# Attention, gate and residual on eight cores: SP's first loads wait for the first twelve token tiles, one Q tile moves up, and the last output block is made in two halves

## The chip, the cores and the metric

The kernel runs on all 8 cores of one Trainium2 chip. Each core computes 1024 of the 8192 tokens, and no core waits for another. The metric is the device time of the slowest core, in microseconds (us). Engines are called PE (matrix multiply), PEld (its weight load), DVE (vector), ACT (scalar), POOL (GpSimd) and SP (sync, which here only starts DMAs).

## The reference

```python
xn = layernorm(x)                              # x: 1 x 8192 x 2048, viewed as tokens of 2048
q, k, v = xn @ Wq.T, xn @ Wk.T, xn @ Wv.T      # 16 heads of 128
scores = 30 * tanh(q k^T / sqrt(128) / 30)     # causal, and only the last 1024 keys
attn = softmax(scores) v
s = attn @ Wo.T
g = silu(xn @ binarized(Wffn).T + bias)        # binarized: sign(w) * mean(|w|) of the row
x = x + s * g
```

## The kernel before

Each core gets a slab of 2048 tokens: its own 1024 and the 1024 ahead of them, called the halo here, which only supply keys and values. A token tile is 128 tokens by 2048 features, f32, 1 MB. Tiles 0 to 7 are the core's own tokens, tiles 8 to 15 the halo (`x_row`).

**The opening.** Token tile t goes through five engines. Its DMA is issued by POOL (L235) into a ring of six buffers `xbuf`. DVE takes the statistics (L554 to L560). POOL computes the reciprocal root (L248), then writes the normalized tile `xn_tm` in two halves (L254), and issues the load of tile t+6 once that is done. PE transposes it, eight blocks for each half (L345), and ACT copies the result into `xn_fm` (L491), the feature-major activations. In between PE makes the projections of head pair 0. There are 20 of them, T = 0 to 19, each 128x512 in one of two PSUM banks `pr_ps`: K tiles (L353), V tiles (L363) and Q tiles (L372). ACT copies each out of PSUM (L516, L519, L523). `block0(T)` says which tile stands at T, and `follow0(T)` which token tile is transposed behind it: tiles 2 and 3 behind T = 0, and tile T+3 behind T = 1 to 12. The order was V V K K V V K K, then four Q tiles, then V V K K twice for the halo. A V tile covers two token tiles and waits for their copies by ACT (`S["xev"]`).

**What each queue holds.** POOL's DMA queue holds, in this order: tiles 0 and 1, the first V weights, tiles 2 and 3, the first K weights, tiles 4, 5, 6 and 7, the first Q weights, tiles 8, 9 and so on. A weight load reads 2 MB of f32 and leaves 1 MB of bf16. SP issues a 256 KB bias load (L171) and a 512 KB piece of the FFN weight into `nat` (L180) as its first two instructions. The next piece waits for `abs_row`, which DVE counts up when it has summed the piece before it (L573). The first sum stands behind the fourth K tile of head pair 1. The bias is first read by POOL ahead of the FFN stage.

**The middle.** For head pairs 1 to 7 PE makes 20 projection tiles each, interleaved with scores and values of the pair before. The FFN stage (L465) has 32 blocks, and then comes the output projection.

**The end.** 32 output blocks of 128x512 are made from 16 matmuls each (L478), in alternating banks. For each block DVE multiplies by the gate (`om`, L673), adds the residual (`out_st`, L678), and SP stores it (L221). The program ends when the last stores have landed.

Waits are semaphores written by hand, and each engine's instructions run in the order in which they are written.

Of the kernel before, what the change touches and what calls it, by code (L numbers as in the profile page):

```python
# [38 lines left out]
def build_nc():  # L39
# [77 lines left out]
        return 192 + n  # L117


    def block0(T):  # L120
        if 8 <= T < 12:
            return None, T - 8
        return ((T if T < 8 else T - 4) // 4), T % 4


    def follow0(T):
        if T == 0:
            return (2, 3)
        return (T + 3,) if T <= 12 else ()


    def w_k(g):
# [35 lines left out]
        return (t * 128 + 1024) % SLAB  # L168

    def prog_sync(e):  # L170
        e.dma_start(out=bias0[:], in_=biasb[:, 0:512]).then_inc(R["bias_ld"][0], 16)  # L171
        def alpha_load(ob):
            row = means[32 * ob:32 * ob + 32].rearrange("p b -> (p b)")
            e.dma_start(out=alpha[ob][:], in_=row.partition_broadcast(128)).then_inc(R["alpha_ld"][ob], 16)

        def nat_load(k):

            if k >= 1:
                e.wait_ge(S["abs_row"], k)
            e.dma_start(out=nat[:], in_=wfr.rearrange("(p b) d -> b p d", b=16)[  # L180
                k // 2, :, (k % 2) * 1024:(k % 2) * 1024 + 1024]).then_inc(R["nat_ld"][0], 16)

        for U in range(32):
            if U < 28:

                k = 5 * (U // 4) + (0 if U % 4 == 0 else U % 4 + 1)
                if k < 32:
                    nat_load(k)
                if U % 4 == 0 and k + 1 < 32:
                    nat_load(k + 1)  # L190
            e.wait_ge(S["norm_done"], U + 1)
# [12 lines left out]
            if U == 27:

                for ob in range(1, 4):
                    alpha_load(ob)
                for ob in range(1, 4):
                    e.dma_start(out=bias_sb[:, ob - 1], in_=biasb[:, ob * 512:ob * 512 + 512]).then_inc(
                        R["bias_ld"][ob], 16)  # L210
        def xr_load(n):
            ob, tc = n // 8, n % 8
            e.dma_start(out=xr[:, n % NXR], in_=xs[1024 + tc * 128:1024 + tc * 128 + 128,
                                                   ob * 512:ob * 512 + 512]).then_inc(R["xr_ld"][n % NXR], 16)

        for n in range(NXR):
            xr_load(n)
        for n in range(32):
            ob, tc = n // 8, n % 8
            e.wait_ge(S["out_done"], n + 1)  # L220
            e.dma_start(out=y[tc * 128:tc * 128 + 128, ob * 512:ob * 512 + 512],  # L221
                        in_=out_st[n % NY][:]).then_inc(R["y_st"][n % NY], 16)
            if n + NXR < 32:
                xr_load(n + NXR)
        for i in range(NY):
            e.wait_ge(R["y_st"][i], 16 * ((32 - i + NY - 1) // NY))

    def prog_gpsimd(e):
        def load(n, src):
# [91 lines left out]
    def prog_tensor(e):  # L321
# [103 lines left out]
        for T in range(20):  # L425
            if T == 0:
                e.wait_ge(R["w_ld"][w_v(0) % NW], w_val(w_v(0)))
            if T == 2:
                e.wait_ge(R["w_ld"][w_k(0) % NW], w_val(w_k(0)))
            if T == 8:  # L430
                e.wait_ge(R["w_ld"][w_q(0) % NW], w_val(w_q(0)))
            a, i = block0(T)
            if a is None:
                q_tile(0, T, i % 2, i // 2)
            elif i < 2:

                e.wait_ge(S["xev"], 8 * a + 4 * i + 4)
                v_tile(0, T, 2 * ((a + 2) % 4) + i)
            else:
                k_tile(0, T, i - 2, (a + 2) % 4)  # L440
            for t in follow0(T):
                x_transpose(t)
        for g in range(1, NG):
# [23 lines left out]
                m.then_inc(S["proj_mm"], 1)  # L467
                attention(7, 8 * ob + tc)
        e.wait_ge(S["o_tr"], 16 * 32)
        for n in range(32):  # L470
            ob, tc = n // 8, n % 8
            T = T_out(n)
            bank_free(T)
            if tc == 0:
                for half in range(2):
                    e.wait_ge(R["w_ld"][w_o(ob, half) % NW], w_val(w_o(ob, half)))
            for dk in range(16):
                m = e.matmul(pr_ps[:, T % 2], o_fm[:, dk, tc * 128:tc * 128 + 128],  # L478
                             w_half(w_o(ob, dk // 8))[:, dk % 8], start=(dk == 0), stop=(dk == 15))
            m.then_inc(S["proj_mm"], 1)  # L480

    def prog_scalar(e):
# [27 lines left out]
            x_evict(t)  # L510
        for T in range(20):
            e.wait_ge(S["proj_mm"], T + 1)
            a, i = block0(T)
            if a is None:
                oc, qb = i % 2, i // 2
                e.copy(q_fm[0][:, oc, qb * 512:qb * 512 + 512], pr_ps[:, T % 2]).then_inc(S["ev_act"], 1)  # L516
            elif i < 2:
                j = 2 * ((a + 2) % 4) + i
                e.copy(v_aug[0][:, 2 * j:2 * j + 2, :, 0:128],  # L519
                       pr_ps[:, T % 2].rearrange("p (c h d) -> p c h d", c=2, h=2)).then_inc(S["ev_act"], 1)  # L520
            else:
                nb = (a + 2) % 4
                e.copy(k_fm[0][:, i - 2, nb * 512:nb * 512 + 512], pr_ps[:, T % 2]).then_inc(S["ev_act"], 1)  # L523
            for t in follow0(T):
                x_evict(t)
                if t == 8:

                    e.dma_start(out=tri[:], in_=trih).then_inc(S["const_ld"], 16)
                    e.dma_start(out=vcol_sb[:], in_=vcol).then_inc(S["const_ld"], 16)
# [19 lines left out]
    def prog_vector(e):  # L549
# [113 lines left out]
                if ob < 3 and tc in (3, 6):  # L663
                    signs(ob + 1, tc // 6)
        gate(31)
        for n in range(32):
            ob, tc = n // 8, n % 8
            T = T_out(n)
            e.wait_ge(S["proj_mm"], T + 1)
            e.wait_ge(S["z_done"], n + 1)  # L670
            if n >= 2:
                e.wait_ge(S["out_done"], n - 1)
            e.tensor_tensor(om[:, n % 2], pr_ps[:, T % 2], zview(tc, ob), ALU.mult).then_inc(S["ev_dve"], 1)  # L673
            e.wait_ge(R["xr_ld"][n % NXR], 16 * (n // NXR + 1))
            if n >= NY:
                e.wait_ge(R["y_st"][n % NY], 16 * (n // NY))
            e.wait_ge(S["ev_dve"], T - 19)
            e.tensor_tensor(out_st[n % NY][:], om[:, n % 2], xr[:, n % NXR], ALU.add).then_inc(S["out_done"], 1)  # L678

    with contextlib.ExitStack() as stack:  # L680
        S = {name: stack.enter_context(nc.semaphore(name)) for name in SEMS}
# [55 lines left out]
```

## Time and profile before

| what | value |
|---|---|
| device time, median of 3 runs | 960.98 us (960.9 to 961.58) |
| the profiled execution: its time | 960.75 us |
| its span, slowest core (core 3) | 959.2 us |
| spans of the 8 cores | 957.4 to 959.2 us |
| busy share PE, PEld, DVE, ACT, POOL | 97%, 60%, 36%, 37%, 13% |
| chain that ended last: PE, DMA | 94%, 3% |
| granted clock of TensorE, mean of core 3 | 0.988 |

The span runs from the first to the last instruction of a core. The profiled execution's own time is 1.55 us more than its span. PE is busy nearly everywhere: in the profile's 40 slices of 24 us its digits are 9, apart from the first two (5 and 7) and the last (7). A reader who looks for time to take away therefore looks at the first 75 us and at the last 5 us.

### The profile page before, as it was taken

Reading aid. Unit: us, or ns where it says so; the run is one execution under the profiler, and the core shown is the slowest. Engines: PE = TensorE matmul, PEld = TensorE weight load, DVE = VectorE, ACT = ScalarE, POOL = GpSimd, SP = SyncE. Lnnn points to the kernel's source line nnn. Section 1 sums busy time; section 2 is a strip of 40 time slices with the busy share of each in tenths; the row PEclk is TensorE's granted clock in tenths of the full one; section 3 lists DMA queues with packets and bytes.
Section 4 is the critical chain, followed back from the end, with each engine's and each line's share of the span. In section 5 each row is a group of like instructions: output and inputs, shape, how many; then the busy total and the mean of one; then the engine's idle time right before and its main releaser. Section 6 shows DMA issues by size and latency. Waiting matters only on the chain.

```text
span 959.2 us, 16272 instructions; the slowest of 8 cores (957.4 to 959.2 us)
## 1 busy us (share of the span) xinstructions
PE 935.0 (97%) x6428; PEld 572.0 (60%) x6428; DVE 346.2 (36%) x747; ACT 355.3 (37%) x374; POOL 127.5 (13%) x145
## 2 busy tenths in 40 slices
PE   5799999999999999999999999999999999999997
PEld 2566647755865785586568558756854554444443
DVE  2673023323332333333333323332424455344443
ACT  1355144435434442444354354434426562100000
POOL 4576000000000000000000000000003343510000
PEclk7799999999999999999999999999999999999999
DMA  8996094261434316144441625333044627569972
GB/s 231 270 319 140 1 153 74 55 117 48 74 72 94 73 37 114 48 94 72 77 89 29 107 59 100 69 76 63 17 78 99 96 33 159 88 101 225 231 201 77
DMA packets 41098, 99.72 MB, mean 104 GB/s; under 512 B 20416, under 2 KB 20544, under 8 KB 33856
## 3 DMA queue, kind: packets, MB, share of 16 engines
q0 software_dynamic: 8064, 58.72, 32.8%
q1 hardware_dynamic: 32528, 39.86, 16.2%
q8 instruction: 52, 0.85, 0.4%
q14 instruction: 22, 0.18, 0.1%
q10 hardware_dynamic: 432, 0.10, 0.0%
HBM read 128.03 MB, written 8.40 MB: 142 GB/s over the span
## 4 chain that ended last, share of the span: by engine, by line
PE 94%; DMA 3%; DVE 1%; POOL 1%; issue 0%; ACT 0%; DVEq 0%; POOLq 0%; ACTq 0%
PE pr_ps L353 23%; PE pr_ps L363 23%; PE pr_ps L478 12%; PE pr_ps L372 12%; PE pr_ps L465 11%; PE o_ps L407 7%; PE s_ps L392 5%; DMA xbuf<-xs 3%; PE s_ps L395 1%; PE s_ps L345 1%; DVE stats L554 0%; POOL xn_tm L254 0%; POOL xbuf L235 0%; DVE wring L580 0%; ACT xn_fm L491 0%
## 5 line engine op out<-in xcount | busy, mean ns | idle before, releaser
L500 ACT ACTIVATE s_ps<-s_ps 128x1024 f32<-128x1024 f32 x144 | 145.2, 1008 | 350.5 <-PE s_ps L392 206.4
L363 PE MATMUL pr_ps<-wring,xn_fm 128*128 128x256 bf16 x2048 | 238.3, 276 | 4.4 <-ACT xn_fm L491 4.4
L353 PE MATMUL pr_ps<-xn_fm,wring 128*128 128x512 bf16 x1024 | 231.0, 379 | 0.0
L363 PEld LDWEIGHTS pr_ps<-wring,xn_fm 128*128 128x128 bf16 x2048 | 201.5, 99 | 36.9 <-issue 4.9
L353 PEld LDWEIGHTS pr_ps<-xn_fm,wring 128*128 128x128 bf16 x1024 | 99.2, 98 | 111.6
L506 ACT ACTIVATE ebuf<-s_ps 128x1024 bf16<-128x1024 f32 x144 | 147.5, 1024 | 21.5 <-ACT s_ps L500 1.3
L372 PE MATMUL pr_ps<-xn_fm,wring 128*128 128x512 bf16 x512 | 114.6, 379 | 0.0
L465 PE MATMUL pr_ps<-wring,xn_fm 128*128 128x512 bf16 x512 | 113.9, 379 | 0.5 <-DVE wring L580 0.5
L478 PE MATMUL pr_ps<-wring,o_fm 128*128 128x512 bf16 x512 | 110.7, 379 | 0.0
L622 DVE CAST k_fm<-pr_ps 128x512 bf16<-128x512 f32 x56 | 38.7, 692 | 177.1 <-PE pr_ps L353 177.1
L625 DVE CAST v_aug<-pr_ps 128x512 bf16<-128x512 f32 x56 | 38.7, 692 | 144.8 <-PE pr_ps L363 144.8
L478 PEld LDWEIGHTS pr_ps<-wring,o_fm 128*128 128x128 bf16 x512 | 50.1, 98 | 60.4
L465 PEld LDWEIGHTS pr_ps<-wring,xn_fm 128*128 128x128 bf16 x512 | 49.8, 98 | 58.7 <-issue 0.9
L372 PEld LDWEIGHTS pr_ps<-xn_fm,wring 128*128 128x128 bf16 x512 | 49.6, 98 | 57.8
L392 PE MATMUL s_ps<-q_fm,k_fm 128*128 128x512 bf16 (+3 forms) x288 | 80.7, 344 | 0.0
L407 PEld LDWEIGHTS o_ps<-v_aug,ebuf 128*128 128x128 bf16 x1152 | 68.0, 97 | 6.7 <-issue 0.3
L407 PE MATMUL o_ps<-v_aug,ebuf 128*128 128x129 bf16 x1152 | 70.6, 219 | 0.0
L554 DVE BATCH_NORM_STATS2 stats<-xbuf 128x6 f32<-128x512 f32 x64 | 39.6, 681 | 30.4 <-DMA xbuf<-xs 29.9
L673 DVE TENSOR_TENSOR om<-pr_ps,xn_fm 128x512 f32<-128x512 f32 x32 | 22.1, 692 | 60.5 <-PE pr_ps L478 60.5
L629 DVE CAST q_fm<-pr_ps 128x512 bf16<-128x512 f32 x28 | 19.4, 692 | 66.7 <-PE pr_ps L372 66.7
L659 DVE TENSOR_TENSOR ubuf<-pr_ps,alpha 128x512 f32<-128x512 f32 x32 | 22.1, 691 | 59.0 <-PE pr_ps L465 58.9
L296 POOL TENSOR_TENSOR ubuf<-ubuf,bias_sb 128x512 f32<-128x512 f32 x24 | 35.9, 1497 | 54.0 <-DVE ubuf L659 54.0
(46 smaller groups left out, 446.8 us busy)
## 6 DMA issues: line engine op xcount, KB each, us to landing
nat<-wfr SPq DMA_DIRECT2D x32, 512.0 KB, 5.8
xbuf<-xs POOLq DMA_DIRECT2D x16, 1024.0 KB, 19.5
wring<-wv POOLq DMA_DIRECT2D x8, 1024.0 KB, 10.5
wring<-wk POOLq DMA_DIRECT2D x8, 1024.0 KB, 10.4
wring<-wq POOLq DMA_DIRECT2D x8, 1024.0 KB, 10.8
wring<-wf POOLq DMA_DIRECT2D x8, 1024.0 KB, 10.1
wring<-wo POOLq DMA_DIRECT2D x8, 1024.0 KB, 14.9
xr<-xs SPq DMA_DIRECT2D x32, 256.0 KB, 9.6
```

The costliest lines, as they stand in the source:

```text
L353: m = e.matmul(pr_ps[:, T % 2], w[:, dk, oc * 128:oc * 128 + 128], xn_fm[:, dk, nb * 512:nb * 512 + 512], start=(dk == 0), stop=(dk == 15))
L363: m = e.matmul(pr_ps[:, T % 2, c * 256:c * 256 + 256], xn_fm[:, dk, rows:rows + 128], w[:, dk], start=(dk == 0), stop=(dk == 15))
L372: m = e.matmul(pr_ps[:, T % 2], w[:, dk, oc * 128:oc * 128 + 128], xn_fm[:, dk, 1024 + nb * 512:1024 + nb * 512 + 512], start=(dk == 0), s ...
L392: m = e.matmul(bank[:, 0:cut], k_fm[p][:, h, (kc + s) * 128:(kc + s + 1) * 128], q_fm[p][:, h, q0:q0 + cut], start=True, stop=True)
L407: m = e.matmul(o_ps[:, j, 0:129], ebuf[:, 9 * qB + slot_of(c), j * 128:j * 128 + 128], v_aug[p][:, 4 * qB + c, h, 0:129], start=(c == j), ...
L465: m = e.matmul(pr_ps[:, T % 2], xn_fm[:, dk, 1024 + tc * 128:1024 + tc * 128 + 128], w_half(w_f(ob, dk // 8))[:, dk % 8], start=(dk == 0), ...
L478: m = e.matmul(pr_ps[:, T % 2], o_fm[:, dk, tc * 128:tc * 128 + 128], w_half(w_o(ob, dk // 8))[:, dk % 8], start=(dk == 0), stop=(dk == 15))
L500: e.activation(s_ps[:, b:b + 2], s_ps[:, b:b + 2], AF.Tanh, scale=float(SCALE / CAP)).then_inc(S["tanh_done"], 1)
L506: e.activation(ebuf[:, 2 * k:2 * k + 2], s_ps[:, b:b + 2], AF.Exp, scale=float(CAP)).then_inc(S["exp_done"], 1)
L554: m = e.bn_stats(stats[:, t % 2, 6 * c:6 * c + 6], xbuf[t % NXB][:, 512 * c:512 * c + 512])
L622: m = e.tensor_copy(k_fm[p][:, oc, nb * 512:nb * 512 + 512], pr_ps[:, T % 2])
L625: m = e.tensor_copy(v_aug[p][:, 2 * j:2 * j + 2, :, 0:128], pr_ps[:, T % 2].rearrange("p (c h d) -> p c h d", c=2, h=2))
```

## The change

There are three edits. SP waits for `xn_done` to reach 24 before its first DMA. That semaphore counts two halves for each token tile, so SP waits until POOL has normalized tiles 0 to 11. The order of the projections of head pair 0 is now V V K K V Q V K K Q Q Q: the first Q tile moves from T = 8 to T = 5, and the second V tile of the second block and its two K tiles move one place back. `follow0` is as it was, so token tile 8 is now transposed behind the Q tile and ahead of that V tile. The last output block is made, multiplied, added and stored in two halves of 256 columns, as steps 31 and 32. The second half lies in the other PSUM bank.

```diff
+    FIRST = ("v", "v", "k", "k", "v", "q", "v", "k", "k", "q", "q", "q")
+
+    def tile0(T):
+        if T >= 12:
+            return ("v" if T % 4 < 2 else "k"), 2 + (T - 12) // 4, T % 2
+        n = FIRST[:T].count(FIRST[T])
+        return FIRST[T], n // 2, n % 2
...
+    def out_block(n):
+        if n < 31:
+            return n // 8, n % 8, 0, 512
+        return 3, 7, 256 * (n - 31), 256 * (n - 30)
...
     def prog_sync(e):
+        e.wait_ge(S["xn_done"], 24)
         e.dma_start(out=bias0[:], in_=biasb[:, 0:512]).then_inc(R["bias_ld"][0], 16)
...
-            if T == 8:
+            if T == 5:
                 e.wait_ge(R["w_ld"][w_q(0) % NW], w_val(w_q(0)))
...
-        for n in range(32):
-            ob, tc = n // 8, n % 8
+        for n in range(33):
+            ob, tc, c0, c1 = out_block(n)
             T = T_out(n)
             bank_free(T)
...
-                m = e.matmul(pr_ps[:, T % 2], o_fm[:, dk, tc * 128:tc * 128 + 128],
-                             w_half(w_o(ob, dk // 8))[:, dk % 8], start=(dk == 0), stop=(dk == 15))
+                m = e.matmul(pr_ps[:, T % 2, c0:c1], o_fm[:, dk, tc * 128:tc * 128 + 128],
+                             w_half(w_o(ob, dk // 8))[:, dk % 8, c0:c1], start=(dk == 0), stop=(dk == 15))
...
-            e.tensor_tensor(om[:, n % 2], pr_ps[:, T % 2], zview(tc, ob), ALU.mult).then_inc(S["ev_dve"], 1)
+            e.tensor_tensor(om[:, n % 2, c0:c1], pr_ps[:, T % 2, c0:c1], zview(tc, ob)[:, c0:c1], ALU.mult).then_inc(S["ev_dve"], 1)
...
-            e.tensor_tensor(out_st[n % NY][:], om[:, n % 2], xr[:, n % NXR], ALU.add).then_inc(S["out_done"], 1)
+            e.tensor_tensor(out_st[n % NY][:, c0:c1], om[:, n % 2, c0:c1], xr[:, x % NXR, c0:c1], ALU.add).then_inc(S["out_done"], 1)
```

The first place is PE's order in the opening, from the transposes of token tile 6 (the first row) on. Each `s_ps` row is one token tile's transposes, `wring` and `xn_fm` on the right of a 128x256 row make a V tile, and L353 or L365 are K tiles, L372 or L384 Q tiles. Before:

```order
10 L345 MATMUL s_ps<-ident,xn_tm 128x128 x16
11 L363 MATMUL pr_ps<-wring,xn_fm 128x256 x32
12 L345 MATMUL s_ps<-ident,xn_tm 128x128 x16
13 L363 MATMUL pr_ps<-wring,xn_fm 128x256 x32
14 L345 MATMUL s_ps<-ident,xn_tm 128x128 x16
15 L353 MATMUL pr_ps<-xn_fm,wring 128x512 x16
16 L345 MATMUL s_ps<-ident,xn_tm 128x128 x16
17 L353 MATMUL pr_ps<-xn_fm,wring 128x512 x16
18 L345 MATMUL s_ps<-ident,xn_tm 128x128 x16
19 L372 MATMUL pr_ps<-xn_fm,wring 128x512 x16
```

The same rows of PE after the change:

```order
10 L357 MATMUL s_ps<-ident,xn_tm 128x128 x16
11 L375 MATMUL pr_ps<-wring,xn_fm 128x256 x32
12 L357 MATMUL s_ps<-ident,xn_tm 128x128 x16
13 L384 MATMUL pr_ps<-xn_fm,wring 128x512 x16
14 L357 MATMUL s_ps<-ident,xn_tm 128x128 x16
15 L375 MATMUL pr_ps<-wring,xn_fm 128x256 x32
16 L357 MATMUL s_ps<-ident,xn_tm 128x128 x16
17 L365 MATMUL pr_ps<-xn_fm,wring 128x512 x16
18 L357 MATMUL s_ps<-ident,xn_tm 128x128 x16
19 L365 MATMUL pr_ps<-xn_fm,wring 128x512 x16
```

Row 12 is tile 7's transposes and row 14 tile 8's. Row 13 was the V tile that needs tile 7, and is now a Q tile that needs tiles 0 to 3. The V tile stands in row 15, behind tile 8.

The second place is the end of DVE's order, the last two blocks. Before:

```order
437 L673 TENSOR_TENSOR om<-pr_ps,xn_fm 128x512
438 L678 TENSOR_TENSOR out_st_58<-om,xr 128x512
439 L673 TENSOR_TENSOR om<-pr_ps,xn_fm 128x512
440 L678 TENSOR_TENSOR out_st_59<-om,xr 128x512
441 L684 UNCONDITIONAL_BRANCH
```

The same end of DVE's order after the change:

```order
437 L684 TENSOR_TENSOR om<-pr_ps,xn_fm 128x512
438 L690 TENSOR_TENSOR out_st_58<-om,xr 128x512
439 L684 TENSOR_TENSOR om<-pr_ps,xn_fm 128x256
440 L690 TENSOR_TENSOR out_st_59<-om,xr 128x256
441 L684 TENSOR_TENSOR om<-pr_ps,xn_fm 128x256
442 L690 TENSOR_TENSOR out_st_60<-om,xr 128x256
443 L696 UNCONDITIONAL_BRANCH
```

Two wide operations at the end have become four of half the width.

## Rows read from the trace of the kernel before

**Rows 1.** The chain that ended last, opening: start us, us, what.

```profile
4.89 32.41 DMA xbuf<-xs
...
41.52 2.38 POOL xn_tm L254 x2
44.63 3.45 PE pr_ps L353 x16
48.09 0.89 PE s_ps L345 x16
...
53.33 3.51 PE pr_ps L363 x32
```

**Rows 2.** DMA queues, 0 to 12 us, core 3: packets, MB, share of 16 engines.

```profile
q0 software_dynamic: 233, 1.76, 44.4%
q1 hardware_dynamic: 288, 0.79, 32.2%
```

**Rows 3.** The same of core 5, whose span is the shortest.

```profile
q0 software_dynamic: 268, 2.02, 53.5%
```

**Rows 4.** Timeline, opening: start us, us, engine, line, operation [idle before <-releaser].

```profile
1.60 1.23 POOL L235 DMA_DIRECT2D xbuf<-xs  x2 [0.45 <-issue]
...
24.17 0.55 POOL L230 DMA_DIRECT2D wring<-wq  x1
...
37.49 5.32 PE L363 MATMUL pr_ps<-wring,xn_fm 128*128 128x256 bf16 x32 [1.25 <-ACT xn_fm L491]
...
44.47 3.62 PE L353 MATMUL pr_ps<-xn_fm,wring 128*128 128x512 bf16 x16
...
55.84 2.47 DVE L554 BATCH_NORM_STATS2 stats<-xbuf 128x6 f32<-128x512 f32 x4 [5.63 <-DMA xbuf<-xs]
...
59.58 3.65 PE L363 MATMUL pr_ps<-wring,xn_fm 128*128 128x256 bf16 x32 [1.87 <-ACT xn_fm L491]
59.97 2.37 POOL L254 TENSOR_SCALAR xn_tm<-xbuf,mv 128x1024 bf16<-128x1024 f32 x2 [0.24 <-POOL mv L248]
...
63.96 3.62 PE L353 MATMUL pr_ps<-xn_fm,wring 128*128 128x512 bf16 x16
```

**Rows 5.** DMA busy tenths in 40 slices of 185.5 to 190.5 us.

```profile
DMA  0000000000000000009409996399996969768909
```

**Rows 6.** POOL's issue before it, in the timeline.

```profile
185.59 0.53 POOL L230 DMA_DIRECT2D wring<-wk  x1 [32.92 <-PE pr_ps L363]
```

**Rows 7.** Windows: us, busy of five engines, granted clock, DMA share, GB/s.

```profile
37.00:41.00 4.00, 3.51 (x19) 2.56 (x20) 3.07 (x8) 0.35 (x1) 0.29 (x1) 0.62 1.02 336
41.00:56.00 15.00, 14.39 (x121) 9.68 (x120) 8.75 (x22) 7.45 (x9) 12.29 (x15) 0.99 1.00 270
```

**Rows 8.** DMA issues between 17 and 25 us, with us to landing.

```profile
wring<-wq POOLq DMA_DIRECT2D x1, 1024.0 KB, 28.6
```

**Rows 9.** Timeline of core 7, tile 8 on POOL.

```profile
60.80 2.37 POOL L254 TENSOR_SCALAR xn_tm<-xbuf,mv 128x1024 bf16<-128x1024 f32 x2 [0.24 <-POOL mv L248]
```

**Rows 10.** Timeline of core 7, PE, the K tile behind tile 8's transposes.

```profile
64.34 3.62 PE L353 MATMUL pr_ps<-xn_fm,wring 128*128 128x512 bf16 x16
```

**Rows 11.** Timeline, the halo's loads and the first reader of `nat`.

```profile
75.92 2.47 DVE L554 BATCH_NORM_STATS2 stats<-xbuf 128x6 f32<-128x512 f32 x4 [1.19 <-DMA xbuf<-xs]
89.15 1.06 PE L345 MATMUL s_ps<-ident,xn_tm 128*128 128x128 bf16 x16
134.71 1.21 DVE L573 TENSOR_REDUCE asum<-nat 128x1 f32<-128x1024 f32 x1
```

**Rows 12.** Timeline, the end.

```profile
954.29 0.69 DVE L673 TENSOR_TENSOR om<-pr_ps,xn_fm 128x512 f32<-128x512 f32 x1 [1.96 <-PE pr_ps L478]
955.09 0.69 DVE L678 TENSOR_TENSOR out_st<-om,xr 128x512 f32<-128x512 f32 x1
```

**Rows 13.** DVE's groups by form: line, operation, shapes, count, busy us, mean ns.

```profile
L601 DVE RECIPROCAL rcol<-o_ps 128x4 f32<-128x4 f32 x32 | 5.9, 183 | 52.3 <-PE o_ps L407 52.3
```

**Rows 14.** DMA queue, 955 to 960 us, core 3.

```profile
q1 hardware_dynamic: 144, 0.26, 14.1%
```

More of the change, by code:

```diff
@@ L217, in prog_sync @@
             xr_load(n)
-        for n in range(32):
-            ob, tc = n // 8, n % 8
+        for n in range(33):
+            ob, tc, c0, c1 = out_block(n)
             e.wait_ge(S["out_done"], n + 1)
-            e.dma_start(out=y[tc * 128:tc * 128 + 128, ob * 512:ob * 512 + 512],
-                        in_=out_st[n % NY][:]).then_inc(R["y_st"][n % NY], 16)
+            e.dma_start(out=y[tc * 128:tc * 128 + 128, ob * 512 + c0:ob * 512 + c1],
+                        in_=out_st[n % NY][:, c0:c1]).then_inc(R["y_st"][n % NY], 16)
             if n + NXR < 32:
@@ L225, in prog_sync @@
         for i in range(NY):
-            e.wait_ge(R["y_st"][i], 16 * ((32 - i + NY - 1) // NY))
+            e.wait_ge(R["y_st"][i], 16 * ((33 - i + NY - 1) // NY))
     def prog_gpsimd(e):
@@ L429, in prog_tensor @@
                 e.wait_ge(R["w_ld"][w_k(0) % NW], w_val(w_k(0)))
-            if T == 8:
+            if T == 5:
                 e.wait_ge(R["w_ld"][w_q(0) % NW], w_val(w_q(0)))
[L432 to L435, printed above, removed]
+            kind, a, i = tile0(T)
+            if kind == "q":
+                q_tile(0, T, i, a)
+            elif kind == "v":
                 e.wait_ge(S["xev"], 8 * a + 4 * i + 4)
@@ L439, in prog_tensor @@
             else:
-                k_tile(0, T, i - 2, (a + 2) % 4)
+                k_tile(0, T, i, (a + 2) % 4)
             for t in follow0(T):
@@ L469, in prog_tensor @@
         e.wait_ge(S["o_tr"], 16 * 32)
-        for n in range(32):
-            ob, tc = n // 8, n % 8
+        for n in range(33):
+            ob, tc, c0, c1 = out_block(n)
             T = T_out(n)
@@ L512, in prog_scalar @@
             e.wait_ge(S["proj_mm"], T + 1)
[L513 to L518, printed above, removed]
+            kind, a, i = tile0(T)
+            nb = (a + 2) % 4
+            if kind == "q":
+                e.copy(q_fm[0][:, i, a * 512:a * 512 + 512], pr_ps[:, T % 2]).then_inc(S["ev_act"], 1)
+            elif kind == "v":
+                j = 2 * nb + i
                 e.copy(v_aug[0][:, 2 * j:2 * j + 2, :, 0:128],
@@ L521, in prog_scalar @@
             else:
-                nb = (a + 2) % 4
-                e.copy(k_fm[0][:, i - 2, nb * 512:nb * 512 + 512], pr_ps[:, T % 2]).then_inc(S["ev_act"], 1)
+                e.copy(k_fm[0][:, i, nb * 512:nb * 512 + 512], pr_ps[:, T % 2]).then_inc(S["ev_act"], 1)
             for t in follow0(T):
@@ L665, in prog_vector @@
         gate(31)
-        for n in range(32):
-            ob, tc = n // 8, n % 8
+        for n in range(33):
+            ob, tc, c0, c1 = out_block(n)
             T = T_out(n)
             e.wait_ge(S["proj_mm"], T + 1)
-            e.wait_ge(S["z_done"], n + 1)
+            e.wait_ge(S["z_done"], min(n, 31) + 1)
             if n >= 2:
                 e.wait_ge(S["out_done"], n - 1)
-            e.tensor_tensor(om[:, n % 2], pr_ps[:, T % 2], zview(tc, ob), ALU.mult).then_inc(S["ev_dve"], 1)
-            e.wait_ge(R["xr_ld"][n % NXR], 16 * (n // NXR + 1))
+            e.tensor_tensor(om[:, n % 2, c0:c1], pr_ps[:, T % 2, c0:c1], zview(tc, ob)[:, c0:c1], ALU.mult).then_inc(S["ev_dve"], 1)
+            x = min(n, 31)
+            e.wait_ge(R["xr_ld"][x % NXR], 16 * (x // NXR + 1))
             if n >= NY:
```

4 lines of the change are left out of this document (removed).

## The prediction, made before the changed kernel had run

> **What bounds the kernel now.** I read the chain that ended last first. It shows in order of time what the end waited for. Up to 37.3 us it is one item, the load of token tile 4 [rows 1]. Then follow DVE's statistics, POOL's normalization until 43.90, and from there on PE, with one break: at 58 us the V tile that starts at 59.58 waits 1.87 us for ACT's copy of tile 7 [rows 4]. From then to the output projection it is all but PE alone. So there are three places where a microsecond taken away is a microsecond at the end: the landing of the loads in the first 56 us, the break at 58 us, and what follows the last matmul.
>
> Second, the DMA queues of the opening. In the first 12 us, q1 (SP's bias and `nat`, 0.79 MB) had 32.2% of the 16 engines, and q0 (POOL's token tiles and weights) 44.4% [rows 2]. The DMA share afterwards is 1.02 and 1.00 [rows 7]: q0 is never short of work, so each later landing stands behind all the bytes ahead of it.
>
> Third, the timeline from 37 to 76 us, for the break and for what would be late next [rows 4]. Last, the rows of the end [rows 12].
>
> **SP's loads.** They are removed from the opening. With the DMA engines idle, a load that POOL issued at 185.59 moved its first bytes at about 187.8 (the nineteenth slice of 0.125 us from 185.5), 2.2 us later [rows 5, 6]. Tile 0 was issued at 1.60 [rows 4], so without q1 the stream could begin at 3.8. From there to 12 us are 8.2 us. q0 had 44.4% of 12 us, 5.3 us [rows 2]. The gain is 2.9 us. On core 5, with 53.5% or 6.4 us [rows 3], it is 1.8 us. The upper end is all of q1's time, 32.2% of 12 us = 3.86 us. By bytes, 0.79 MB at the 336 GB/s of 37 to 41 us is 2.35 us, and at the 270 GB/s of 41 to 56 us 2.9 us [rows 7]. I take 2.5 us, between the two, since the slowest cores count but a shared memory may give part of it back, and keep 1.8 and 3.86. Tile 4's and tile 8's landings then both move by 2.5 us, and with them POOL, ACT and PE.
>
> What hides the other side: `nat` is first read at 134.71 us [rows 11], the bias not before the FFN stage. The held loads start when tile 11 is normalized, in front of tile 14's landing. Behind SP's wait stand only the second `nat` piece, which waits for that sum anyway, and the transposes of head pair 0's output. DVE waited for tile 14 until 75.92 [rows 11]. If all the held bytes (3.86 us) go ahead of it, it lands at 75.92 - 2.5 + 3.86 = 77.3. Tile 8 took from 55.84 to 59.97 + 2.37 = 62.34, so 6.5 us, from landing to normalized [rows 4], which gives 83.8 for tile 14. PE asks for tile 14 at 89.15 [rows 11] less some 3.4 = 85.7. The cover is 1.9 us, and the cost nothing.
>
> The Trainium skill ("DMA: Bandwidth & Descriptors", section Rules for kernel authors) says the contrary of this edit: issue a DMA early and wait late, so that its cost overlaps. By that rule the held loads would lose their overlap and nothing would be won. The rows show the early place to be the expensive one here. The same page (section Queues, rings and completion order) says that an engine takes its queues in turn; by it q0 loses what q1 moves, as the sum has it.
>
> **The Q tile.** At the break PE has finished tile 7's transposes and waits for ACT. A Q tile needs only tiles 0 to 3 and its weights. These were issued at 24.17 and landed 28.6 us later, at 52.8 [rows 4, 8]; that is 4.9 us ahead of the break, and both move by 2.5. So the Q tile fills the 1.87 us. It is no longer than the V tile that stood there (3.62 and 3.65 us, rows 4), and there is one Q tile fewer later, so PE's work stays the same. But not all of the 1.87 comes back, since tile 8 is late next. Before the shift: the Q tile runs from 59.58 - 1.87 = 57.7 to 61.2, and tile 8 is normalized at 62.34. From the end of a normalization to the first matmul behind its transposes are 44.47 - 43.90 = 0.57 us [rows 1, 4]. The V tile could start at 62.91; before, the tile behind the same transposes started at 63.96. That is 1.05 us, and as PE then asks for tiles 9 and 10 as soon as POOL has them, POOL's pace keeps it at that. On core 7, whose tile 8 comes later, it is 64.34 - (60.80 + 2.37 + 0.57) = 0.6 us [rows 9, 10]. As the slowest core counts I take 0.9 us, and keep 0.6 and, should tile 8 come earlier still, the whole stall of 1.87.
>
> **The last block.** Two DVE operations of 0.69 us stand behind the last matmul [rows 12]. There is none of 256 columns. Between 4 columns (183 ns) [rows 13] and 512 (690 ns) a column costs 1.0 ns, so 256 cost 0.435 us. Two operations save 0.51 us; the ends are nothing and one half of each, 0.69 us. Those of the first half run while PE makes the second: 0.87 us of DVE beside 1.75 us of matmuls. The store of 256 KB took 14.1% of 5 us, 0.70 us [rows 14]. Half the bytes save at most 0.35; I take 0.3, and nothing at the other end, since its pieces are smaller. PE pays for narrower matmuls: 32 of 256 columns took 3.51 us on the chain, 16 of 512 took 3.45 [rows 1], so 0.06 us. The bank of the second half is free, as the block before has been read out of it by then. The sum is 0.75 us, with ends at -0.06, if DVE and the store give nothing, and 0.69 + 0.35 - 0.06 = 1.0.
>
> **The sum.** 2.5 + 0.9 + 0.75 = 4.15 us. The profiled execution took 960.75 us (its span of 959.2 and 1.55 around it), so 956.6. The median of the runs is 960.98, which is 0.23 above it, and I put the forecast halfway, at 956.7. With the ends of each term the time goes from 960.75 - 3.86 - 1.87 - 1.0 = 954.0 to 960.75 - 1.8 - 0.6 + 0.06 = 958.4.
>
> **The rivals.**
> - The hold does not reach the path: something other than the queued bytes sets when tiles 4 and 8 land, and the freed time is lost in slower packets. For it speaks that the same full DMA share moves 270 GB/s in one stretch and 336 in another [rows 7]; against it, that core 5's q0 had 1.1 us more of the engines by 12 us than core 3's [rows 2, 3] while q1 had the same bytes, and its span is shorter. Then only 0.9 + 0.75 are left: 959.1 us.
> - The clock eats a part. The second V tile (37.49 us, 5.32 long) ran partly at 1.2 GHz; the granted clock of 37 to 41 us was 0.62 [rows 4, 7]. Wholly at 1.2 GHz it would take twice 3.51 = 7.0 us and end 1.7 us later, at 44.5. The 16 transposes of tile 4 take 0.89 us [rows 1], so the next K tile would start at 45.4 where it started at 44.47, 0.9 us late; the rest of the delay is covered, as tile 4 was not normalized before 43.90. That gives 957.6. The Trainium skill ("TensorE: Matmul & The Clock Gate", Part 1) also says that the number of cold matmuls varies from run to run.
> - Slower, by one mechanism: the low clock goes on past the second V tile, into the K tiles that carry the chain from 44.47 us. Each tile there costs 3.45 us more. It decides from the second tile on: 956.6 + 6.9 = 963.5 us. Against it: PE is busy for 14.39 of the 15 us from 41 to 56, and its granted clock there is 0.99, the 2.4 GHz level [rows 7].
> - The change doesn't do what it says, because the Q tile waits for its weights. They stand ahead of tile 8 in the same queue, with 4.9 us to spare. No chance of its own.
>
> **How the numbers follow.** Forecast 0.75; hold off the path 0.12; clock on the second V tile 0.08; slower 0.05. A run of this kernel can be told from no change beyond 0.2%, here 1.9 us, so the line is at 959.06. The first rival, at 959.1, lies on it and is shared out: faster 0.75 + 0.08 + 0.06 = 0.89, same 0.06, slower 0.05. The range leaves out the last bit below, where every term would be at its top, and takes in the first rival above: 954.7 to 959.2.
>
> **What would show it.** In the first 12 us q1 is empty. Tile 4's statistics start at about 34.9 and tile 8's at about 53.3 instead of 55.84. PE's idle time of 1.87 us is gone and short waits on POOL stand before the transposes of tiles 8 to 10. From the start of the last `om` to the end of the last `out_st` are 0.97 us, where there were 1.49 [rows 12]. If tile 8 lands less than 1.5 us earlier, the first term is wrong. If a wait on POOL of over 1.5 us stands ahead of tile 8's transposes, the second is.

## The result, and the profile after

The changed kernel is faster by 0.25%: the ratio of its time to that of the kernel before is 0.9975, with a 95% interval of 0.9967 to 0.9983. The medians of the 13 runs of each are 959.31 and 961.2 us. Two of the 13 runs had a lower granted clock on some cores and took longer, and the ratio, like every ratio and mean span below, leaves such runs out; the median of the other 11 is 958.72. The forecast was 956.7, 4.3 us below the median that it started from, and 2.4 us came. The median of all runs lies 0.1 us above the stated range (954.7 to 959.2), the one that the ratio belongs to inside it.

Core 3 is the slowest of the profiled execution again, at 956.8 us. The first fence is its page, the second the start of its tile loads and the stretch around the old break in the timeline (start us, us, engine, line, operation, idle before and what ended it).

```profile
span 956.8 us, 16316 instructions; the slowest of 8 cores (954.7 to 956.8 us)
...
PE 93%; DMA 5%; DVE 1%; POOL 1%; issue 0%; DVEq 0%; POOLq 0%
```

```profile
9.01 2.47 DVE L565 BATCH_NORM_STATS2 stats<-xbuf 128x6 f32<-128x512 f32 x4 [7.29 <-DMA xbuf<-xs]
...
23.71 2.47 DVE L565 BATCH_NORM_STATS2 stats<-xbuf 128x6 f32<-128x512 f32 x4 [7.70 <-DMA xbuf<-xs]
...
36.23 2.47 DVE L565 BATCH_NORM_STATS2 stats<-xbuf 128x6 f32<-128x512 f32 x4 [6.27 <-DMA xbuf<-xs]
...
55.74 2.47 DVE L565 BATCH_NORM_STATS2 stats<-xbuf 128x6 f32<-128x512 f32 x4 [6.59 <-DMA xbuf<-xs]
...
56.38 3.62 PE L384 MATMUL pr_ps<-xn_fm,wring 128*128 128x512 bf16 x16
...
59.86 2.37 POOL L266 TENSOR_SCALAR xn_tm<-xbuf,mv 128x1024 bf16<-128x1024 f32 x2 [0.24 <-POOL mv L260]
...
61.19 0.61 PE L357 MATMUL s_ps<-ident,xn_tm 128*128 128x128 bf16 x8 [1.19 <-POOL xn_tm L266]
...
62.37 0.61 PE L357 MATMUL s_ps<-ident,xn_tm 128*128 128x128 bf16 x8 [0.57 <-POOL xn_tm L266]
...
62.81 3.66 PE L375 MATMUL pr_ps<-wring,xn_fm 128*128 128x256 bf16 x32
```

Three things are to be seen. Tiles 0, 2, 4 and 8 (the four DVE rows) start at 9.01, 23.71, 36.23 and 55.74. Tile 0 is 3.3 us earlier than before (12.31 there), but tile 4 only 1.2 (37.39) and tile 8 only 0.1 (55.84, rows 4). The Q tile stands at 56.38 without a wait, where PE had been idle for 1.87 us. In its place PE waits for POOL twice, 1.19 and 0.57 us, once for each half of tile 8 (both `s_ps` rows): the break has moved, and behind it is DMA. The chain that ended last says the same, with DMA at 5% of the span instead of 3%.

The end came as forecast (the last rows of DVE in the timeline; before, rows 12):

```profile
953.23 0.42 DVE L684 TENSOR_TENSOR om<-pr_ps,xn_fm 128x256 f32<-128x256 f32 x1 [0.79 <-PE pr_ps L490]
953.76 0.42 DVE L690 TENSOR_TENSOR out_st<-om,xr 128x256 f32<-128x256 f32 x1
```

From the start of the last `om` to the end of `out_st` are 0.95 us, where there were 1.49; 0.97 was forecast.

One core of one execution is a thin base here. In the means over all eight cores of the profiled executions, tiles 0, 2, 4 and 8 start at 11.7, 24.1, 37.1 and 55.8 us before, and at 9.0, 22.7, 35.7 and 54.5 after. The gain is 2.7 us at tile 0 and 1.3 to 1.4 us from tile 2 on. Which execution stands for "before" matters: a kernel with the same opening (the last block in two halves alone, below) has 11.8, 24.6, 37.4 and 56.7, and against it the gain is 2.8 us at tile 0 and 1.8 to 2.2 from tile 2 on.

### The profile page after: what moved, and what is told of

Same layout as the page of the kernel before. It is cut to its first block, busy times and chain, and to the rows that moved or that the text cites. A ratio compares the mean times of both kernels' runs of the same rounds, so it can differ in the third digit from the quotient of the medians.

```text
span 956.8 us, 16316 instructions; the slowest of 8 cores (954.7 to 956.8 us)
## 1 busy us (share of the span) xinstructions
PE 935.1 (98%) x6444; PEld 573.6 (60%) x6444; DVE 345.7 (36%) x749; ACT 355.6 (37%) x374; POOL 127.5 (13%) x145
## 4 chain that ended last, share of the span: by engine, by line
PE 93%; DMA 5%; DVE 1%; POOL 1%; issue 0%; DVEq 0%; POOLq 0%
PE pr_ps L365 22%; PE pr_ps L375 22%; PE pr_ps L490 12%; PE pr_ps L477 11%; PE pr_ps L384 11%; PE o_ps L419 7%; PE s_ps L404 5%; DMA xbuf<-xs 5%; PE s_ps L407 1%; PE s_ps L357 1%; DVE stats L565 1%; POOL xn_tm L266 0%; DVE wring L591 0%; POOL xbuf L247 0%; POOL mv L260 0%
## 5 line engine op out<-in xcount | busy, mean ns | idle before, releaser
L365 PE MATMUL pr_ps<-xn_fm,wring 128*128 128x512 bf16 x1024 | 231.0, 379 | 0.0
L365 PEld LDWEIGHTS pr_ps<-xn_fm,wring 128*128 128x128 bf16 x1024 | 99.1, 98 | 111.7
L384 PE MATMUL pr_ps<-xn_fm,wring 128*128 128x512 bf16 x512 | 114.6, 379 | 0.0
L490 PE MATMUL pr_ps<-wring,o_fm 128*128 128x512 bf16 (+1 forms) x528 | 110.7, 373 | 0.0
L477 PEld LDWEIGHTS pr_ps<-wring,xn_fm 128*128 128x128 bf16 x512 | 49.8, 98 | 58.7 <-issue 0.9
L384 PEld LDWEIGHTS pr_ps<-xn_fm,wring 128*128 128x128 bf16 x512 | 49.6, 98 | 57.8
L684 DVE TENSOR_TENSOR om<-pr_ps,xn_fm 128x512 f32<-128x512 f32 (+1 forms) x33 | 22.3, 675 | 59.6 <-PE pr_ps L490 59.6
L308 POOL TENSOR_TENSOR ubuf<-ubuf,bias_sb 128x512 f32<-128x512 f32 x24 | 35.9, 1498 | 54.0 <-DVE ubuf L670 54.0
```

The source lines that it names most:

```text
L365: m = e.matmul(pr_ps[:, T % 2], w[:, dk, oc * 128:oc * 128 + 128], xn_fm[:, dk, nb * 512:nb * 512 + 512], start=(dk == 0), stop=(dk == 15))
L384: m = e.matmul(pr_ps[:, T % 2], w[:, dk, oc * 128:oc * 128 + 128], xn_fm[:, dk, 1024 + nb * 512:1024 + nb * 512 + 512], start=(dk == 0), s ...
L477: m = e.matmul(pr_ps[:, T % 2], xn_fm[:, dk, 1024 + tc * 128:1024 + tc * 128 + 128], w_half(w_f(ob, dk // 8))[:, dk % 8], start=(dk == 0), ...
L490: m = e.matmul(pr_ps[:, T % 2, c0:c1], o_fm[:, dk, tc * 128:tc * 128 + 128], w_half(w_o(ob, dk // 8))[:, dk % 8, c0:c1], start=(dk == 0), ...
```

## The experiments

All runs give two numbers: the time's ratio to the kernel before in the same series, and the mean span, which is the mean of the eight cores' spans over the runs. A mean over eight cores moves by less from run to run (by 0.1 to 0.4 us) than the slowest core does. The kernel before has 958.8 us in the first series (27 runs), 958.9 in the second (11) and 958.2 in the third (23). Its slowest core is on average 0.9 to 1.1 us above the mean. The changed kernel's mean span is 956.1 (11 runs), 2.7 below the first series; where another kernel is set against it, each is first taken against the kernel before. A ratio's interval is 0.8 to 1.3 us to either side, so the differences between two of these kernels rest on the mean spans and the traces more than on the ratios. The diffs stand against the changed kernel, but for one that says otherwise; `...` marks what they leave out.

### One edit at a time

The hold alone:

```diff
-    FIRST = ("v", "v", "k", "k", "v", "q", "v", "k", "k", "q", "q", "q")
+    FIRST = ("v", "v", "k", "k", "v", "v", "k", "k", "q", "q", "q", "q")
...
-            if T == 5:
+            if T == 8:
...
-        for n in range(33):
+        for n in range(32):
```

> The kernel before with the hold alone: SP waits for twelve normalized tiles, order of tiles and last block as before. In the trace of the changed kernel tile 0 landed 2.1 to 4.1 us earlier on the cores, but tile 8 only 1.25 us earlier in the mean of eight cores, and 0.1 on core 3. Theory A (the hold moves the first two tiles by its whole term and the weight loads give more than half of it back): tile 0's statistics start at about 9 us, tile 4's at about 35.7 in the mean, and the device time falls by 1.0 to 1.6 us, to about 959.8. Theory B (the prediction's term, the small shift in the one trace was chance): it falls by 2.5 us, to 958.6. Theory C (the gain of the changed kernel is the Q tile's and the last block's alone): no change, 960.9 to 961.4.

Ratio 0.9987 (0.9976 to 0.9997), so 1.25 us faster; the mean span fell by 1.3. Tiles 0, 2, 4 and 8 start at 8.8, 22.8, 35.9 and 55.0 in the mean of the cores. Theory A holds in its numbers; what took the rest is looked at below. It was not the low clock: the K tile behind the second V tile starts on all eight cores within 0.24 us of what tile 4's normalization allows.

The Q tile alone, with the hold and the halves undone:

```diff
-        e.wait_ge(S["xn_done"], 24)
...
-        for n in range(33):
+        for n in range(32):
```

> The kernel before with the Q tile alone in T = 5. Prediction's step: 0.9 us, to 960.2, with 0.6 to 1.1 by core; PE's wait of 1.87 us for ACT is gone and a wait for POOL of about 1.2 us in all stands ahead of tile 8's transposes. Rival: tile 8's landing takes it all and the time is unchanged (under 0.3 us).

Ratio 1.0001 (0.9992 to 1.0011): no gain that can be told from zero, as the rival said; the mean span fell by 0.2. Its slowest core in the profiled execution, core 4, shows why (timeline):

```profile
58.41 2.47 DVE L562 BATCH_NORM_STATS2 stats<-xbuf 128x6 f32<-128x512 f32 x4 [6.52 <-DMA xbuf<-xs]
59.07 3.62 PE L381 MATMUL pr_ps<-xn_fm,wring 128*128 128x512 bf16 x16
...
62.53 2.36 POOL L263 TENSOR_SCALAR xn_tm<-xbuf,mv 128x1024 bf16<-128x1024 f32 x2 [0.24 <-POOL mv L257]
63.87 0.61 PE L354 MATMUL s_ps<-ident,xn_tm 128*128 128x128 bf16 x8 [1.18 <-POOL xn_tm L263]
...
65.04 0.61 PE L354 MATMUL s_ps<-ident,xn_tm 128*128 128x128 bf16 x8 [0.57 <-POOL xn_tm L263]
65.48 3.66 PE L372 MATMUL pr_ps<-wring,xn_fm 128*128 128x256 bf16 x32
```

Tile 8 starts at 58.41, while core 7 of the kernel before had it normalized from 60.80, against 62.53 here [rows 9]. The V tile starts at 65.48. In the old order a V tile would have run from 59.07 + 1.87 = 60.94 to 64.6, and tile 8's transposes would have waited for the same 62.53 + 2.36: the tile behind them would have started at the same 65.46. So on a core with a late tile 8 the Q tile is worth nothing, and here such a core sets the time. In the four profiled executions of kernels whose loads are as before (this one, the kernel before and the next two), tile 8's latest start on any core was 56.7, 57.8, 58.1 and 58.4. The prediction had been worked out from the one with 56.7. These are one execution of each, and the three later ones come from one series.

The last block in two halves alone is the changed kernel without its other two edits; the Q tile and the halves together are it without the hold, the first of these lines alone:

```diff
-        e.wait_ge(S["xn_done"], 24)
...
-    FIRST = ("v", "v", "k", "k", "v", "q", "v", "k", "k", "q", "q", "q")
+    FIRST = ("v", "v", "k", "k", "v", "v", "k", "k", "q", "q", "q", "q")
...
-            if T == 5:
+            if T == 8:
```

> The kernel before with the last block in two halves alone. Prediction's step: 0.75 us, to 960.4 (0.51 from DVE, 0.3 from the store, 0.06 lost on PE). Rival: only DVE's part comes, 0.45 us; or the fixed part of the store grows with two stores and it is under 0.2.

Ratio 0.9992 (0.9983 to 1.0001), 0.8 us, with no change just inside the interval; the mean span fell by 0.73, against 0.75 forecast.

> The changed kernel with the hold undone: Q tile and two halves, SP's loads first. If the terms add, 0.9 + 0.75 = 1.65 us below before, 959.5, about the time of the changed kernel itself (1.9 to 2.4 us below before); then the hold gives the changed kernel only 0.3 to 0.8 us. By theory B of the hold it would be 2.5 us slower than the changed kernel.

Ratio 0.9993 (0.9983 to 1.0002), 0.7 us, with no change inside the interval; the mean span fell by 1.05, 0.3 more than with the halves alone. The changed kernel, which is this one with the hold, has a mean span 1.6 us lower. That lies between the expectation's two numbers for the hold, 0.3 to 0.8 and 2.5.

### Why the hold gained 1.3 us and not 2.5

The DMA slices from 2 to 7 us, 0.125 us each, on core 3, before and after (the busy tenths):

```profile
DMA  0219459828999979969398687999509695993899
```

```profile
DMA  0622000089809889000000736999989918979919
```

Before, SP's queue keeps the engines busy from 2.2 us. After, the identity load is gone by 2.5. Then comes one packet per engine of tile 0 from 3.0 to 4.0, then nothing, and POOL's stream runs from 4.75 only. The prediction had let it run from 3.8.

The same queue, q0, had moved this much by 10 us, and between 14 and 18 us, on core 3 (packets, MB, share of the 16 engines), first before and then after:

```profile
q0 software_dynamic: 139, 1.07, 32.4%
...
q0 software_dynamic: 99, 0.75, 105.6%
```

```profile
q0 software_dynamic: 226, 1.72, 68.9%
...
q0 software_dynamic: 75, 0.61, 99.2%
```

At 10 us q0 is ahead by 0.65 MB, which at 330 GB/s is 2.0 us, not 2.5. From 14 to 18 us, in the first V weights, it moves 0.61 MB instead of 0.75 with the engines full in both.

A fixed window can hold more of the weights in one kernel than in another, so I also read it by bytes, in the mean of the eight cores. Tiles 0 and 1 are the first 2.1 MB of q0, and the V weights the next 1.05. In the four kernels with loads as before, the first 2.1 MB have moved at 12.8 to 13.0 us and the weights take 5.7 to 6.1 us more. With the hold, alone or in the changed kernel, the 2.1 MB have moved at 11.0 to 11.1 us and the weights take 6.4 to 6.5. They take 6.4 to 6.8 in four more kernels below in which SP loads nothing up to 20 us. Of a lead of 1.7 to 2.0 us at tile 1, 1.0 to 1.5 are left behind the weights and 0.9 to 1.4 at 5.0 MB.

The share of the engines shows the same loss in the prediction's own terms. The kernel before and the one with two halves alone needed 18.4 and 18.7 us of engine time for q0's first 5.0 MB, and q1's loads took 3.4 and 3.6 us. With the hold, alone and in the changed kernel, the same 5.0 MB took 20.5 us. So of the 3.4 to 3.6 us that were freed, 1.8 to 2.1 went in slower packets of q0, over half of it already in tiles 0 and 1. The engines stood idle for 0.3 to 0.4 us more, as the stream began late, and 0.9 to 1.4 us were left.

Tiles 0 and 1 by SP, ahead of its hold:

```diff
+        for t in range(2):
+            e.dma_start(out=xbuf[t % NXB][:], in_=xs[x_row(t):x_row(t) + 128, :]).then_inc(R["xs_ld"][t], 16)
         e.wait_ge(S["xn_done"], 24)
...
-        x_load(0)
-        x_load(1)
         load(w_v(0), wv[0])
...
```

> The changed kernel, with token tiles 0 and 1 loaded by SP (ahead of its hold) instead of by POOL; POOL starts with the first V weights. In the trace of the changed kernel POOL's queue moved one packet per engine at 3 to 4 us, then nothing, and streamed only from about 5.0 us, while SP's queue in the kernel before moved data from 2.3 us. Theory A (the hold gained 1.3 us and not 2.5 because POOL's stream starts at 5.0 and not at 3.8, and leaves the DMA engines idle there): SP's tiles fill 2.3 to 5.0, tiles 2, 4 and 8 land about 2 us earlier than in the changed kernel, and the time falls by 1.5 to 2.5 us below it, to about 4 us below the kernel before. Theory B (the memory shared by eight cores sets the later landings, whenever the stream starts): tile 0 lands earlier, tile 8 as in the changed kernel, and the time is within 0.5 us of it.

Ratio 0.9958 (0.9946 to 0.9971), mean span 3.5 us below before: 0.9 us better than the changed kernel by the mean spans, and 1.6 by the ratios. But tile 8 starts at 54.2 us in the mean instead of 54.5, and tile 1 at 18.5 instead of 12.5, as it shares the engines with the V weights. Neither theory has it whole: SP's tiles began to move at about 2.2 us, and only 0.1 to 0.5 us of that reached the landings from tile 2 on. The better time went with a smaller spread: tile 8's latest start on a core is 54.7, against 55.7.

A second `nat` piece beside the running stream (the diff is against the kernel before):

```diff
+        e.dma_start(out=nat[:], in_=wfr.rearrange("(p b) d -> b p d", b=16)[0, :, 0:1024]).then_inc(S["nat_x"], 16)
+        e.wait_ge(S["nat_x"], 16)
...
```

> The kernel before with one more 512 KB piece on SP's queue in the opening (the first piece of the weight is read twice, one after the other). It prices bytes when POOL's stream already runs, which it does after 5 us. Theory A (bytes have their full price once the stream runs): 0.52 MB at 330 GB/s are 1.6 us more, 962.8. Theory B (bytes on SP's queue cost only about half, 1.3 us for 0.79 MB): 0.85 us more, 962.1.

Ratio 1.0029 (1.0017 to 1.0040), 2.8 us slower; the mean span rose by 2.5. Both theories were too low: 0.52 MB cost 1.6 to 1.8 times what its bytes would at 330 GB/s (1.6 us). The second of the two pieces, issued at 7.53 us, moved between 12 and 21 us, beside the first V weights, and tile 8 came 3.3 us later.

SP held only until tile 0 is normalized:

```diff
-        e.wait_ge(S["xn_done"], 24)
+        e.wait_ge(S["xn_done"], 2)
```

> The changed kernel with SP held only until token tile 0 is normalized (about 15.5 us) instead of tile 11. SP's 0.79 MB then fall wholly into the time in which POOL's stream runs. Theory A (in the kernel before, 0.51 of SP's 0.79 MB had moved by 5 us, before POOL's stream could flow, so that place was cheap): this place is dearer than the early one, tile 8 lands 2.4 us (by bytes at 330 GB/s) to 4.8 us (at the price of the extra piece, 3.2 us for 0.52 MB) later than in the changed kernel, and the time is 2 to 4.5 us above it, slower than the same kernel with SP's loads first (960.4). Theory B (the bytes cost the same wherever they stand): 1.3 us above the changed kernel, 960.2.

Ratio 0.9987 (0.9978 to 0.9996), 1.2 us above the changed kernel by the ratios, as theory B said, and 1.9 by the mean spans, just under theory A's 2. SP's bytes moved from 20 us on, beside token tiles and the K weights. Tiles 4 and 8 start 2.1 and 1.9 us later than in the changed kernel in the means of the profiled executions. By the ratios this kernel is 0.6 us faster than the one with SP's loads first and the other two edits, by the mean spans 0.3 us slower. So theory A, that the early place was cheap, isn't borne out: the same 0.79 MB cost 1.3 to 1.7 us at 2 us, and 1.2 to 1.9 at 20 us.

POOL's first load later:

```diff
+                if k == 5:
+                    m.then_inc(S["idle_n"], 1)
...
+        e.wait_ge(S["idle_n"], 1)
         x_load(0)
...
```

> The changed kernel with POOL's first load held until PE has made six of its idle matmuls, so that it is issued at about 4.4 us instead of 1.6, 2.8 us later. Theory A (each later landing stands behind the bytes ahead of it, so a late start goes through whole): tiles 2, 4 and 8 land 2.8 us later, and the time rises by about 2.8 us. Theory B (the memory or something else sets the pace of the first weight load and catches up): tile 0 lands 2.8 us later, tile 2 by under 2, and the time rises by under 2 us.

Ratio 0.9997 (0.9988 to 1.0006), 2.1 us slower than the changed kernel, and 2.8 us in the mean span, each against before. Tiles 0, 2, 4 and 8 start 2.8, 3.2, 2.9 and 2.7 us later. From tile 0 on nothing catches up, which is theory A. But the expectation had the issue at 4.4 us, and the trace has it at 5.23, 3.6 us later than the 1.60 of the changed kernel (core 3, timeline):

```profile
5.23 1.23 POOL L247 DMA_DIRECT2D xbuf<-xs  x2 [4.07 <-PE o_ps L341]
```

So 0.8 us of the delay never reached tile 0. The DMA slices show where it went (core 3, 5 to 10 us, 0.125 us each):

```profile
DMA  0000000000009903792543919979193394997994
```

The first packets move at 6.5 us, 1.3 us after the issue, and all but continuously from there. In the changed kernel they moved 1.4 us after the issue too, but then came 0.75 us of nothing, and the stream ran only 3.15 us after the issue. Both issue the same row of loads, so the row alone doesn't make the pause; what differs is when it is issued. The first weight load takes 6.8 us here, so the slow rate goes with the missing SP traffic and not with the moment at which the stream begins.

### Why the Q tile gained nothing, and what it is worth

The first Q weights behind tile 8:

```diff
-            if t == 1:
+            if t == 2:
                 load(w_q(0), wq[0])
```

> The changed kernel, with the first Q weights queued behind token tile 8 instead of ahead of tile 8. Theory A (the Q tile gives almost nothing because tile 8 and, right behind, tile 9 land late on the slowest core): tile 8 lands some 5 us earlier and PE no longer waits for it, tile 9 lands as before and becomes the bound, which leaves 0.3 to 0.8 us below the changed kernel. Theory B (POOL's pace of 4.33 us for a tile holds PE, not the landings): no change, under 0.2 us. Against both: the Q weights now land at about 54.5 us, where the Q tile wants them at 55.5 to 56.4, and a core where they are late loses that.

Ratio 0.9962 (0.9948 to 0.9975, 4 runs), 1.2 us better than the changed kernel by the ratios and 0.9 by the mean spans, above theory A's 0.3 to 0.8. Tile 8 starts at 49.1 in the mean, and tile 9 at 58.7 is the bound (timeline of the slowest core):

```profile
56.97 3.62 PE L384 MATMUL pr_ps<-xn_fm,wring 128*128 128x512 bf16 x16
...
61.31 3.66 PE L375 MATMUL pr_ps<-wring,xn_fm 128*128 128x256 bf16 x32
...
63.43 2.37 POOL L266 TENSOR_SCALAR xn_tm<-xbuf,mv 128x1024 bf16<-128x1024 f32 x2 [0.24 <-POOL mv L260]
...
65.94 0.61 PE L357 MATMUL s_ps<-ident,xn_tm 128*128 128x128 bf16 x8 [0.52 <-POOL xn_tm L266]
```

PE goes from the Q tile to the V tile without a wait, and waits 0.52 us for tile 9's second half.

The same load order with the old order of tiles:

```diff
-    FIRST = ("v", "v", "k", "k", "v", "q", "v", "k", "k", "q", "q", "q")
+    FIRST = ("v", "v", "k", "k", "v", "v", "k", "k", "q", "q", "q", "q")
...
-            if t == 1:
+            if t == 2:
                 load(w_q(0), wq[0])
...
-            if T == 5:
+            if T == 8:
```

> The changed kernel with the old order of tiles (first Q tile at T = 8) and the first Q weights behind tile 8. Compared with the kernel that has the Q tile at T = 5 and the same load order (957.8, mean span of its cores 955.4), it says what the Q tile is worth when tile 8 is early. Theory A (the Q tile's worth is hidden only by the late tile 8): PE waits 1.87 us for ACT again, and the time is 1 to 1.9 us above that kernel, 959 to 959.7. Theory B (the Q tile is worth nothing in any order, as tile 9 or POOL holds PE): within 0.3 us of it.

Ratio 0.9972 (0.9961 to 0.9982), so 1.0 us slower than with the Q tile, and 1.4 us in the mean span. The wait is back (timeline):

```profile
57.51 3.65 PE L375 MATMUL pr_ps<-wring,xn_fm 128*128 128x256 bf16 x32 [1.87 <-ACT xn_fm L503]
```

So the Q tile is worth 1.0 to 1.4 us where the token tiles behind it are in time, and next to nothing where they are not.

### Better versions

SP's tiles 0 and 1 together with the later Q weights:

> Both edits of the two kernels above on the changed kernel: tiles 0 and 1 by SP, first Q weights behind tile 8. If both theories A hold the gains add: 1.5 to 2.5 and 0.3 to 0.8 us, so 2 to 3 us below the changed kernel and about 4.5 to 5 below the kernel before.

Ratio 0.9958 (0.9946 to 0.9971), the same as with SP's two tiles alone, and 0.6 us lower in the mean span: the gains did not add in the time, and in part in the mean span. Tile 1 at 18.6 us now delays the first two V tiles; the slowest core's second one begins at 38.4 us, where PE waits 2.7 us for ACT, while the changed kernel's began at 36.8.

Tile 0 alone by SP:

```diff
+        e.dma_start(out=xbuf[0][:], in_=xs[x_row(0):x_row(0) + 128, :]).then_inc(R["xs_ld"][0], 16)
         e.wait_ge(S["xn_done"], 24)
...
-        x_load(0)
         x_load(1)
...
-            if t == 1:
+            if t == 2:
                 load(w_q(0), wq[0])
...
```

> The changed kernel with token tile 0 alone loaded by SP (tile 1 stays with POOL) and the first Q weights behind tile 8. With tiles 0 and 1 both on SP, tile 1 landed only at 18 us, beside the V weights, and PE's first V tile began 6 us later than in the changed kernel. Theory: with tile 0 alone the stream still starts at 2.3 us, tile 1 lands by 12 us, the first V tile starts at 22 us, and the time is the lowest of all, 956.5 to 957.4. Rival: no different from the kernel with both (957.6), since the landings of tiles 4 and 9 set it.

Ratio 0.9944 (0.9932 to 0.9956), 955.64 us, 5.3 us below before: the fastest of all, and below the forecast of its own expectation. Tiles 1, 2, 4 and 9 start at 11.7, 21.9, 34.4 and 56.1 us in the mean of the cores. What bounds its opening now is in the timeline of the slowest core:

```profile
34.56 2.47 DVE L568 BATCH_NORM_STATS2 stats<-xbuf 128x6 f32<-128x512 f32 x4 [5.90 <-DMA xbuf<-xs]
35.84 6.12 PE L375 MATMUL pr_ps<-wring,xn_fm 128*128 128x256 bf16 x32 [1.25 <-ACT xn_fm L503]
...
38.68 2.37 POOL L266 TENSOR_SCALAR xn_tm<-xbuf,mv 128x1024 bf16<-128x1024 f32 x2 [0.24 <-POOL mv L260]
...
42.69 3.62 PE L365 MATMUL pr_ps<-xn_fm,wring 128*128 128x512 bf16 x16
```

Tile 4 is normalized at 41.05 and the next K tile could start at 41.6. The second V tile takes 6.12 us: the granted clock is 0.50, the 1.2 GHz level, up to 39 us, and 0.66 on average from there to its end. It holds PE until 41.8, and the K tile starts at 42.69. From there to 70 us PE waits for nothing. The rival "the clock eats a part" has become the bound on this core, at a price of 1.1 us; over the eight cores it is 0.5 in the mean, and three of them are still held by tile 4.

## Why the prediction was right in its direction and wrong in its size

- **What bounds the kernel:** the three places were the right ones. Each edit took away what it was said to: q1 is empty in the first 12 us, PE's wait of 1.87 us is gone, and four narrow operations stand at the end.
- **SP's loads, 2.5 us: this term was mis-sized.** It measured 1.25 us alone and 1.6 together with the other two edits. Two steps failed. The first is "without q1 the stream could begin at 3.8". The 2.2 us from issue to first bytes came from a single load in the middle of the program; in the opening the stream ran from 4.75 us, 3.15 us after the issue. That cost 0.3 to 0.4 us of idle engines. The second and larger one is in "q0 had 44.4% of 12 us, 5.3 us [rows 2]. The gain is 2.9 us": it takes q0's bytes to need the same engine time with q1 gone. They needed more, 8.1 us instead of 6.8 for the first 2.1 MB and 20.5 instead of 18.4 for 5.0 MB. So tile 4's and tile 8's landings didn't move by 2.5. This is the first rival, "the freed time is lost in slower packets". It took about half of the term, not all. The lower end of 1.8 us, from core 5, did not hold either: both values lie below it, though the interval of the first (0.3 to 2.3 us) reaches over it.
- **The held bytes and tile 14: nothing, as forecast.** No wait of PE stands between 66 and 90 us.
- **The Q tile, 0.9 us: mis-sized too, nothing alone.** "Tile 8 is late next" was right. The step that failed is "as the slowest core counts I take 0.9". In the profiled executions of the changed kernel and of the three others that have the Q tile or the halves without the hold, the slowest core is the one where tile 8 is latest. In the kernel before it was not: core 3 was slowest, core 7 had the latest tile 8. How late it is differs from execution to execution: 56.7 to 58.4 us. In the profiled one the latest core had 0.6 us, and with a tile 8 later by another 0.6 there is nothing left. The lower end of 0.6 was no lower end. In the changed kernel the waits in the break's place were 1.19 + 0.57 = 1.76 us on the slowest core, over the 1.5 that the prediction named as its sign against this term. With the hold and the halves beside it, the Q tile is worth 0.35 us by the ratios and 0.65 by the mean spans.
- **The last block, 0.75 us:** measured 0.73 to 0.8, and DVE's operations 0.42 us against 0.435. Number and mechanism agree for DVE's part; how much of the rest the smaller store brought, no run takes apart.
- **The clock:** on the changed kernel's core 0 the second V tile took 6.56 us and the K tile behind it was 0.7 us late, but that core was not the slowest, and tile 8 hid it. In the fastest kernel it costs 1.1 us on the slowest core.
- **The rule against the hold:** with SP's loads first or at 20 us, the time is 1.2 to 1.9 us above the kernel that holds them back to 74 us. The Trainium skill ("DMA: Bandwidth & Descriptors", section Rules for kernel authors) has it that a DMA should be issued early and waited for late; the runs go against it for these loads.
- **The sum:** 1.25 + 0 + 0.8 = 2.05 us for the three edits alone, against 2.4 together and 4.15 forecast.
- **Where luck came in:** with the lower end of every term the prediction's own sum stopped at 958.4, and the median behind the ratio, 958.72, lies above that. It is inside the range only because the range was drawn up to 959.2 to take in the first rival. By its own signs the prediction has its first term wrong too: tile 8 starts 0.1 us earlier on core 3 and 1.25 in the mean, under the 1.5 it asked for.

**What stays open.** Why q0's packets are slower when SP's traffic is missing isn't settled. The weights are slow with POOL's stream early or late, so the moment of its start doesn't decide it. That SP's traffic puts the 16 engines out of step, so that tiles and weights mix, would fit, but no run shows it. Why POOL's stream pauses in the first 4.75 us, and not when it is issued at 5.23, is open too. Nor is it settled why the extra `nat` piece cost 2.5 to 2.8 us for 0.52 MB, and SP's 0.79 MB only 1.2 to 1.9 at either place.

## What to carry to other kernels

A wait that is filled with other work is worth what is left when the next late thing is read on the worst core of several executions, not on the slowest core of one. Where a queue is full for 50 us, read the gain of a freed transfer at the landing that PE waits for, not at the first one: here 2.7 us at tile 0 were 1.4 at tile 4. And freed engine time is not time won, as the packets that stay can take longer. What each queue can do in the first microseconds is a thing to look up slice by slice; giving the first tile to the queue that starts earliest, and putting a weight load behind the tile that is needed sooner, brought 2.3 to 3 us on top of the change.

## What the runs showed of the hardware

- With SP's loads held, POOL's first loads moved one packet per engine (16 packets, 0.13 MB) at about 3 us and streamed only from 4.75 us, 3.15 us after the first issue at 1.60 (core 3). The same loads issued at 5.23 us moved from 6.5 us, 1.3 us later, without such a pause. SP's queue, issued at 1.06, moved data from 2.2 us.
- The same bytes of one queue take more engine time when the other queue's are gone: 18.4 and 18.7 us for 5.0 MB with SP's 0.79 MB beside them, 20.5 us without.
- Tile 1 on SP's queue beside weights on POOL's landed 6 us later than behind tile 0 on POOL's queue (18.5 against 12.5 us).
- The price of a byte in a full queue isn't one number. 0.79 MB cost 1.2 to 1.9 us, and 0.52 MB of strided rows beside a weight load 2.5 to 2.8 us.
- The landings differ from execution to execution on a core. Two kernels with the same opening differ at tile 8 by up to 2.9 us on a core and by 0.9 in the mean of the eight; over the four kernels with loads as before, tile 8 starts at 55.0 to 58.4 us.
